# Spreading MoE routing weights over partitions: SBUF to SBUF transfers of fp32 rows in place of TensorE products with a 0/1 table

## Chip, cores and metric

One Trainium2 chip, the same program on 8 cores. Each core handles 512 tokens of its own (half of one batch row); no core talks to another. The metric is device time in microseconds of the slowest core for one execution. Lower is better.

## What is computed

A causal attention block (16 query heads, one shared key/value head, model width 256) with residual and layer norm, and then a mixture of 32 experts with residual and layer norm. The second half is what the change touches:

```python
x = _layernorm(x + _L0_attn_ref(x, Wq, Wk, Wv, Wo))
# router: softmax over 32 experts, top 8; four of the eight may be rerouted by similarity
combine = jnp.sum(one_hot(rerouted_indices, E) * routing_weights[..., None], axis=1)   # [tokens, 32]
def expert_step(y, params):
    wgu, wd, cw = params
    g, u = jnp.split(x @ wgu.T, 2, axis=-1)
    h = silu(g) * u                         # 96 hidden features per expert
    y = y + h @ wd.T * cw[:, None]          # cw: one weight per token for this expert
    return (y, None)
x = _layernorm(x + y)
```

All 32 experts are computed for every token; `combine` is zero where a token does not use the expert.

## The kernel before

**Layout.** In the expert part tokens lie along the free dimension (512 columns) and hidden features along the 128 partitions. The 32 x 96 = 3072 hidden features are cut into 24 chunks of 128 (`CHUNKS`), so a chunk holds features of two experts: 96 + 32, 64 + 64 or 32 + 96 rows. Products are done in fp32r in three passes of high and low parts (`passes`, L619 and the lines around it).

**Per chunk.** `gate_up` (TensorE, 24 matrix products of 512 columns at L619) makes gate and up in PSUM. `tanh` (ScalarE, L756) and `multiply` (VectorE, L978 and L984) make `bb`, the product silu(g) * u, in one of `NB` = 18 buffers. `weigh` (VectorE, L992) multiplies `bb` by `cwb`, the routing weights of the chunk: a tile of 128 partitions x 512 tokens, in which each row is the weight row of the expert that the feature belongs to. The result `hf` (3 buffers, `NHF`) is cut into a high part by ScalarE (L762) and a low part by GpSimd (L1113, first 8 chunks) or VectorE (L999, the other 16). `down` (TensorE, 12 products of 256 columns at L619, tiles `ring<-wd,hr`) adds the chunk into the output `y_ps`, which stays in PSUM over all 24 chunks.

**Where `cwb` comes from.** The combine weights `cw` (128 tokens x 4 slots x 32 experts, fp32) are cut by VectorE into three bf16 parts `cwp` (L957 to L966), turned by TensorE (L612) into `misc`, and copied by ScalarE (L749) into `cwT`, 96 partitions (3 parts x 32 experts) x 512 tokens in bf16. For each chunk one TensorE product (L648) of a 96 x 128 slice of the 0/1 table `sel` with `cwT` sums the three parts and writes the right row into each of the 128 rows of `cwb`, in a PSUM bank (`pv` and `misc` in turn). `sel` is 576 KB in DRAM and is loaded once by GpSimd's queue (L1118).

**Order.** All engines walk one list, `PLAN`. Its attention part comes from a small planner; the expert part is a plain loop over i (`make_plan`): gate and up of job i + 6, routing steps at i = 6, 7 and 15 (`"coefficients"`, `LAG - 1`), `weigh` of chunk i - 16 (`LAG`), `down` of chunk i - 19 (`DLAG`). So gate and up of all chunks end at i = 23 while weigh runs from i = 16 to 39 and down from i = 19 to 42: eight steps have gate, weigh and (from the fourth on) down; the last 16 have weigh and down alone. VectorE's routing steps are a generator, of which `ROUTE_SHARE` says how many pieces run inside each `multiply`. Expert weights come in pieces of 384 KB through three `stage` buffers; the first 11 are fetched from GpSimd's queue, the 13 later ones from SyncE's (SP) queue, each once the piece before it in its buffer has been cut. SP does nothing else in the expert part until it stores the output (L453).

Of the kernel before, what the change touches and what calls it, by code (L numbers as in the profile page):

```python
# [26 lines left out]
P = 128  # L27
# [15 lines left out]
PARTS = 3  # L43
# [28 lines left out]
NPR = 6  # L72
AHEAD = 6

RB = 3
# [173 lines left out]
def block_program(nc, xT, xo, Wqkv, Wo, gateT, guT, dT, sim, ident_d, iota_d, rankw_d, kab_d, krow_d, qrow_d,  # L249
                  signs_d, sel_d, out_d):  # L250
    with ExitStack() as ctx:
# [11 lines left out]
        ones, half_pow = sb("ones", [P, P]), sb("half_pow", [P, SLOTS])  # L263
        sel = sb("sel", [PARTS * E, CHUNKS * P], BF16)

# [6 lines left out]
        xr = [sb(f"xr{i}", [P, KC, NTOK], F32R) for i in range(2)]  # L272
        cwT = sb("cwT", [PARTS * E, NTOK], BF16)

# [23 lines left out]
        with ExitStack() as late:  # L298
            sbl = lambda name, shape, dt=F32: late.enter_context(nc.sbuf_tensor(name, shape, dt))
            bb = [sbl(f"bb{r}", [P, NTOK]) for r in range(NB)]  # L300
            th, ga = [sbl(f"th{r}", [P, NTOK]) for r in range(2)], [sbl(f"ga{r}", [P, NTOK]) for r in range(2)]
            hf = [sbl(f"hf{r}", [P, NTOK]) for r in range(NHF)]
            hr = [[sbl(f"hr{r}{i}", [P, NTOK], F32R) for i in range(2)] for r in range(NH)]

            with ExitStack() as routing_only:
                sbr = lambda name, shape, dt=F32: routing_only.enter_context(nc.sbuf_tensor(name, shape, dt))
                G = SLOTS
                nmax, esum, re = sbr("nmax", [P, G]), sbr("esum", [P, G]), sbr("re", [P, G])
                ex, probs = sbr("ex", [P, G, E]), sbr("probs", [P, G, E])
                top, idx, idxf = sbr("top", [P, G, TOPK]), sbr("idx", [P, G, TOPK], U32), sbr("idxf", [P, G, TOPK])  # L310
                wsum, wclip, winv, w8 = sbr("wsum", [P, G]), sbr("wclip", [P, G]), sbr("winv", [P, G]), sbr("w8", [P, G, TOPK])
                oh = sbr("oh", [P, G, TOPK, E])
                ohT, simrow = sbr("ohT", [P, G, P]), sbr("simrow", [P, G, SEL, E])
                prod = sbr("prod", [P, G, SEL, SEL, E])
                cand, best, keep = sbr("cand", [P, G * SEL, SEL]), sbr("best", [P, G * SEL]), sbr("keep", [P, G * SEL])
                eq, wt, wm = sbr("eq", [P, G * SEL, SEL]), sbr("wt", [P, G * SEL, SEL]), sbr("wm", [P, G * SEL])
                picked, moved = sbr("picked", [P, G * SEL, SEL]), sbr("moved", [P, G * SEL, SEL])
                move, added, coef = sbr("move", [P, G * SEL]), sbr("added", [P, G, SEL]), sbr("coef", [P, G, TOPK])
                prod2, cw, cwr = sbr("prod2", [P, G * TOPK, E]), sbr("cw", [P, G, E]), sbr("cwr", [P, G, E])
                cwp = sbr("cwp", [P, G, PARTS * E], BF16)  # L320
            r2, stats2, mv2 = sbl("r2", [P, SLOTS, D]), sbl("stats2", [P, SLOTS, 6]), sbl("mv2", [P, SLOTS, 2])
            veps2, rstd2 = sbl("veps2", [P, SLOTS]), sbl("rstd2", [P, SLOTS])
            ob = sbl("ob", [P, SLOTS, D])
# [8 lines left out]

        y_ps, cwb = [ring[n // 2][:, (n % 2) * D:(n % 2 + 1) * D] for n in range(SLOTS)], [pv, misc]

# [7 lines left out]
        kab_loaded, ident_loaded = sem("kab_loaded"), sem("ident_loaded")  # L342
        rows_loaded, masks_loaded, sel_loaded = sem("rows_loaded"), sem("masks_loaded"), sem("sel_loaded")
        late_loaded, sim_zero, sim_loaded = sem("late_loaded"), sem("sim_zero"), sem("sim_loaded")
# [15 lines left out]
        simrow_ready, prod_ready, coef_ready = sem("simrow_ready"), sem("prod_ready"), sem("coef_ready")  # L360
        prod2_ready, cwp_ready, cwT_ready = sem("prod2_ready"), sem("cwp_ready"), sem("cwT_ready")
        staged = [sem(f"staged{r}") for r in range(NSTAGE)]
        restaged = [sem(f"restaged{r}") for r in range(NSTAGE)]
        cut_high, low_cut = sem("cut_high"), {engine: sem(f"low_cut_{engine}") for engine in ("POOL", "DVE")}
        g_done, u_done, th_done, ga_done, bb_done = sem("g_done"), sem("u_done"), sem("th_done"), sem("ga_done"), sem("bb_done")
        cwb_done, h_done, hhi_done, d_done = sem("cwb_done"), sem("h_done"), sem("hhi_done"), sem("d_done")
        hlo_done, tail_lo_done, y_done = sem("hlo_done"), sem("tail_lo_done"), sem("y_done")
# [47 lines left out]
        with nc.Block() as block:  # L415

            @block.sync
            def _(sp):
# [27 lines left out]
                for n in range(1, len(CHAINS)):  # L446
                    maxima_rows(n)
                for k in range(len(EARLY_PIECES), len(PIECES)):
                    cut_done(sp, k - NSTAGE)
                    fetch(sp, k)  # L450
                for j in range(SLOTS):
# [5 lines left out]
            def _(pe):  # L457
# [137 lines left out]
                def route(step):  # L595
                    misc_read(MISC.index(("route", step)))
                    for g in range(G):
# [12 lines left out]
                        if step == "coefficients":  # L610
                            pe.wait_ge(cwp_ready, 1)
                            last = nc.tensor.matmul(misc[0:PARTS * E, slot(g)], cwp[:, g], identb[:], start=True, stop=True)  # L612
                    last.then_inc(misc_ready, 1)
# [9 lines left out]
                def gate_up(n):  # L623
# [9 lines left out]
                    for what, (dst, done, read) in enumerate(((g_ps[n % 2], g_done, ga_done), (u_ps[n % 2], u_done, bb_done))):  # L633
                        if n >= 2:
# [4 lines left out]
                               range(KC)).then_inc(done, 1)  # L639

                def weigh(k):

                    if k == 0:
                        pe.wait_ge(cwT_ready, 1)
                        pe.wait_ge(sel_loaded, 16)
                    if k >= 2:
                        pe.wait_ge(h_done, k - 1)
                    nc.tensor.matmul(cwb[k % 2][:], sel[:, k * P:(k + 1) * P], cwT[:], start=True, stop=True).then_inc(cwb_done, 1)  # L648

# [23 lines left out]
                for kind, *step in PLAN:  # L673
                    if kind == "ring":
                        maxima_unit(*step)
                    elif kind == "score":
                        scores(*step)
                    elif kind == "values":
                        values(*step)
                    elif kind == "finish" and step[2] == "PE":  # L680
                        finish(*step[:2])
                    elif kind == "route":
                        route(*step)
                    elif kind == "gate":
                        gate_up(*step)
                    elif kind == "weigh":
                        weigh(*step)
                    elif kind == "down":
                        down(*step)

            @block.scalar
            def _(act):
# [43 lines left out]
                def route(step):  # L736
# [11 lines left out]
                    if step == "coefficients":  # L748
                        nc.scalar.copy(cwT[:], misc[0:PARTS * E, :]).then_inc(cwT_ready, 1)  # L749

# [40 lines left out]
            def _(dve):  # L791
# [86 lines left out]
                def routing():  # L878
# [73 lines left out]
                    dve.wait_ge(prod2_ready, 1)  # L952
                    k = link(nc.vector.reduce_sum(cw[:], prod2[:].rearrange("p (g k) e -> p g e k", g=G), AX.X))
                    yield
                    then(k)

                    k = link(nc.vector.tensor_copy(cwp[:, :, 0:E], cw[:]))  # L957
                    yield
                    then(k)
                    k = link(nc.vector.tensor_tensor(cwr[:], cw[:], cwp[:, :, 0:E], ALU.subtract))  # L960
                    yield
                    then(k)
                    k = link(nc.vector.tensor_copy(cwp[:, :, E:2 * E], cwr[:]))
                    yield
                    then(k)
                    nc.vector.tensor_tensor(cwp[:, :, 2 * E:3 * E], cwr[:], cwp[:, :, E:2 * E], ALU.subtract).then_inc(cwp_ready, 1)  # L966

# [19 lines left out]
                def weigh(k):  # L987
                    dve.wait_ge(cwb_done, k + 1)
                    dve.wait_ge(bb_done, JOB_OF[k] + 1)
                    if k >= NHF:  # L990
                        low_done(dve, k - NHF)
                    nc.vector.tensor_tensor(hf[k % NHF][:], bb[k % NB][:], cwb[k % 2][:], ALU.mult).then_inc(h_done, 1)  # L992

# [64 lines left out]
            def _(pool):  # L1058
# [57 lines left out]
                for k in range(NSTAGE):  # L1116
                    fetch(pool, k)
                pool.dma_start(sel[:], sel_d).then_inc(sel_loaded, 16)  # L1118
                pool.wait_ge(set_up, 1)
# [19 lines left out]
INPUTS = ["xT", "xo", "Wqkv", "Wo", "gateT", "guT", "dT", "sim", "ident", "iota", "rankw", "kab", "krow", "qrow",  # L1139
          "signs", "sel"]  # L1140


def shape_constants():
# [14 lines left out]
    for row in range(CROWS):  # L1158
        qrow[row, row * HALF:(row + 1) * HALF] = 1
    expert = np.arange(CHUNKS * P) // FF  # L1160
    return {
# [4 lines left out]
        "signs": np.ascontiguousarray(np.concatenate([-np.eye(P, dtype=f), maskM, early, late], axis=1)),  # L1166
        "sel": (np.arange(PARTS * E)[:, None] % E == expert[None, :]).astype(f),
    }
# [70 lines left out]
```

## Time and profile before

| | us |
|---|---|
| median of 3 runs (lowest to highest) | 246.77 (244.38 to 247.13) |
| the profiled execution | 245.84 |
| span of its slowest core, core 2 | 243.8 |
| spans of the eight cores | 238.9 to 243.8 |
| TensorE busy in that span | 214.4 (88%) |
| VectorE / ScalarE / GpSimd busy | 155.2 / 105.2 / 78.9 |
| share of the chain that ended last | PE 74%, DVE 8%, issue 7%, DMA 5% |

The span runs from the first to the last instruction of the core; 2.0 us of the profiled execution lie outside it. Attention and projections fill roughly the first 130 us, the expert part the rest; weigh starts at 178 us and the epilogue (second layer norm and store) at 236 us. A matrix product's busy time overlaps its neighbours', so the chain of waits, which gives each its own share, is the better price of one.

### The profile page before, as it was taken

How to read it: one execution, taken by the hardware profiler on the slowest of the kernel's cores; microseconds unless marked ns; L12 is line 12 of the kernel's file. 1: busy time of each engine (PE TensorE's matmuls, PEld its weight loads, DVE VectorE, ACT ScalarE, POOL GpSimd, SP SyncE). 2: the span in 40 equal slices, each digit the busy share in tenths (PEclk: the TensorE clock that was granted, in tenths of full speed). 3: DMA queues.
4: the chain of work that ended last, by engine and by line, in shares of the span. 5: the costliest groups of instructions: out<-in, count | busy, mean ns of one | idle time of the engine just before them, and what ended most of it. 6: DMA issues, size and time to landing. Idle time of an engine off the chain costs nothing.

```text
span 243.8 us, 5542 instructions; the slowest of 8 cores (238.9 to 243.8 us)
## 1 busy us (share of the span) xinstructions
PE 214.4 (88%) x1632; PEld 149.1 (61%) x1632; DVE 155.2 (64%) x307; ACT 105.2 (43%) x196; POOL 78.9 (32%) x94
## 2 busy tenths in 40 slices
PE   0593978999999999999799979999699999999990
PEld 0452723454543344433789958877578888899980
DVE  0055585889979986200364875898555357798865
ACT  0164113547675856688223424443123423455410
POOL 0401253375557331000000235949024422533302
PEclk9997576999999999999999999999899999999996
DMA  6564897222323000320000040261400002020002
GB/s 93 168 98 104 182 213 192 67 70 67 89 65 115 0 5 0 108 92 0 3 3 3 0 132 0 60 184 32 115 0 0 3 1 62 7 65 0 3 0 87
DMA packets 9971, 15.15 MB, mean 62 GB/s; under 512 B 2349, under 2 KB 7085, under 8 KB 9944
## 3 DMA queue, kind: packets, MB, share of 16 engines
q1 hardware_dynamic: 7960, 9.16, 14.5%
q0 software_dynamic: 1584, 5.20, 9.0%
q10 hardware_dynamic: 400, 0.44, 0.7%
q8 instruction: 15, 0.25, 0.5%
q14 instruction: 12, 0.10, 0.1%
HBM read 13.53 MB, written 0.52 MB: 58 GB/s over the span
## 4 chain that ended last, share of the span: by engine, by line
PE 74%; DVE 8%; issue 7%; DMA 5%; ACT 2%; POOL 1%; DVEq 0%; POOLq 0%; ACTq 0%; SPq 0%
PE ring L619 17%; PE scored L619 16%; PE pv L549 10%; PE ring L500 7%; PE scored L527 7%; DMA wqkv<-in_Wqkv 3%; DMA qs<-mrow 2%; DVE mx L834 2%; PE scored L464 2%; PE scored L476 1%; PE misc L588 1%; PE pv L648 1%; PE ring L504 1%; PE misc L648 1%; PE scored L467 1%
## 5 line engine op out<-in xcount | busy, mean ns | idle before, releaser
L619 PE MATMUL scored<-xr,wg 128*128 128x512 f32 (+1 forms) x270 | 56.0, 359 | 0.8 <-issue 0.6
L834 DVE TENSOR_REDUCE mx<-ring 128x1 f32<-128x512 f32 (+1 forms) x80 | 52.5, 683 | 6.3 <-PE ring L504 3.5
L716 ACT ACTIVATE pr<-scored 128x512 f32<-128x512 f32 x72 | 41.0, 601 | 25.7 <-PE scored L527 11.2
L619 PEld LDWEIGHTS scored<-xr,wg 128*128 128x128 f32 x270 | 44.4, 193 | 7.8 <-issue 1.5
L619 PE MATMUL ring<-wd,hr 128*128 128x256 f32 x288 | 39.7, 295 | 0.2 <-DVE hr L999 0.2
L619 PEld LDWEIGHTS ring<-wd,hr 128*128 128x128 f32 x288 | 37.4, 191 | 0.9 <-issue 0.4
L500 PE MATMUL ring<-ks,qs 104*128 104x512 bf16 (+1 forms) x96 | 33.1, 379 | 1.5 <-DVE mx L834 1.0
L1084 POOL TENSOR_TENSOR wg<-stage,wg 128x768 fp32r<-128x768 f32 x16 | 29.1, 1829 | 16.3 <-ACT wg L770 16.1
L549 PE MATMUL pv<-pr,vs 128*32 128x128 f32 x576 | 29.3, 283 | 1.1 <-ACT pr L716 1.0
L978 DVE SCALAR_TENSOR_TENSOR ga<-th,scored 128x512 f32<-128x512 f32 (+1 forms) x30 | 17.3, 577 | 20.1 <-ACT th L756 19.8
L762 ACT CAST hr<-hf 128x512 fp32r<-128x512 f32 x24 | 14.9, 620 | 33.5 <-DVE hf L992 24.7
L756 ACT ACTIVATE th<-scored 128x512 f32<-128x512 f32 (+1 forms) x30 | 15.4, 513 | 27.4 <-PE scored L619 26.1
L527 PE MATMUL scored<-qs,ks 107*128 107x512 bf16 x64 | 22.8, 391 | 1.2 <-DMA qs<-mrow 1.2
L549 PEld LDWEIGHTS pv<-pr,vs 128*32 128x32 f32 x576 | 11.9, 108 | 18.9 <-issue 18.8
L1113 POOL TENSOR_TENSOR hr<-hf,hr 128x512 fp32r<-128x512 f32 x8 | 10.3, 1292 | 28.1 <-ACT hr L762 28.1
L619 PE MATMUL ring<-xr,wg 128*128 128x512 f32 (+1 forms) x90 | 19.1, 348 | 0.0
L500 PEld LDWEIGHTS ring<-ks,qs 104*128 104x128 bf16 x96 | 10.0, 105 | 13.7 <-issue 10.4
L1084 POOL TENSOR_TENSOR wd<-stage,wd 128x768 fp32r<-128x768 f32 x7 | 13.5, 1924 | 13.1 <-ACT wd L770 13.0
L770 ACT CAST wg<-stage 128x768 fp32r<-128x768 f32 x16 | 13.2, 831 | 9.4 <-DMA stage<-in_guT 9.3
L619 PEld LDWEIGHTS ring<-xr,wg 128*128 128x128 f32 x90 | 14.8, 189 | 2.3 <-issue 0.3
L504 PE MATMUL ring<-signs,identb 128*128 128x128 bf16 x64 | 15.5, 249 | 0.0
L999 DVE TENSOR_TENSOR hr<-hf,hr 128x512 fp32r<-128x512 f32 x16 | 14.2, 887 | 0.3 <-ACT hr L762 0.3
(159 smaller groups left out, 223.5 us busy)
## 6 DMA issues: line engine op xcount, KB each, us to landing
stage<-in_guT POOLq DMA_DIRECT2D x8, 384.0 KB, 4.7
stage<-in_guT SPq DMA_DIRECT2D x8, 384.0 KB, 3.4
stage<-in_dT SPq DMA_DIRECT2D x5, 384.0 KB, 3.2
qs<-qp SPq DMA_DIRECT2D x24, 64.0 KB, 2.6
stage<-in_dT POOLq DMA_DIRECT2D x3, 384.0 KB, 3.5
xt<-in_xT SPq DMA_DIRECT2D x2, 512.0 KB, 8.1
sel<-in_sel POOLq DMA_DIRECT2D x1, 576.0 KB, 12.0
x_own<-in_xo SPq DMA_DIRECT2D x1, 512.0 KB, 5.3
```

The costliest lines, as they stand in the source:

```text
L500: last = nc.tensor.matmul(bank[:, col:col + keys], qs[0:XROWS, a * HH + h, slot(j)], ks[0:XROWS, k0:k0 + keys], start=True, stop=not diag)
L504: last = nc.tensor.matmul(bank[:, own:own + P], identb[:], maskM, start=False, stop=True)
L527: last = nc.tensor.matmul(view, keys, qs[0:MROWS, h0:h0 + STRIPS, slot(j)], start=True, stop=kb < 2 * j)
L549: last = nc.tensor.matmul(dst, vs[:, kb, :], src, start=(kb == 0 and i == 0), stop=late_only)
L619: last = nc.tensor.matmul(dst, lhs(a, c), rhs(b, c), start=(first and i == 0), stop=(stop and i == len(pairs) - 1))
L716: nc.scalar.activation(pr[x % NPR][:], scored[x % RB][:], ACT.Exp, scale=SCALE).then_inc(exp_done, 1)
L756: nc.scalar.activation(th[n % 2][:, t0:t1], g_ps[n % 2][:, t0:t1], ACT.Tanh, scale=0.5).then_inc(th_done, 1)
L762: nc.scalar.copy(hr[k % NH][0][:], hf[k % NHF][:]).then_inc(hhi_done, 1)
L834: nc.vector.tensor_reduce(dst, bank[:, 0:len(unit) * keys].rearrange("p (n k) -> p n k", k=keys), AX.X, ALU.max).then_inc(ring_free, 1)
L978: nc.vector.scalar_tensor_tensor(ga[n % 2][:, now], th[n % 2][:, now], 1.0, g_ps[n % 2][:, now], ALU.add, ALU.mult).then_inc(ga_done, 1)
L999: nc.vector.tensor_tensor(hr[k % NH][1][:], hf[k % NHF][:], hr[k % NH][0][:].bitcast(F32), ALU.subtract).then_inc(tail_lo_done, 1)
L1084: nc.gpsimd.tensor_tensor(low, stage[k % NSTAGE][:], high.bitcast(F32), ALU.subtract).then_inc(low_cut["POOL"], 1)
```

## The change

Three bf16 parts, table and product per chunk go. `cw` stays fp32, is turned by an fp32 transpose into `cwT` of 32 partitions (one row of 2 KB per expert), and for every chunk SP issues two transfers from SBUF to SBUF. Each reads one row of `cwT`, one partition, again and again by a step of zero and writes it to 96, 64 or 32 partitions of one of three `cwb` buffers (`NCW`), now in SBUF. `broadcast(k)` first waits until chunk k - 3 has been weighed. VectorE's weigh waits for both transfers (32 increments) in place of the TensorE product, and reads `bb` and `cwb` both from SBUF.

```diff
+NCW = 3
-        sel = sb("sel", [PARTS * E, CHUNKS * P], BF16)
+        cwb = [sb(f"cwb{r}", [P, NTOK]) for r in range(NCW)]
-        cwT = sb("cwT", [PARTS * E, NTOK], BF16)
+        cwT = sb("cwT", [E, NTOK])
...
-                for k in range(len(EARLY_PIECES), len(PIECES)):
-                    cut_done(sp, k - NSTAGE)
-                    fetch(sp, k)
+
+                def broadcast(k):
+
+                    if k >= NCW:
+                        sp.wait_ge(h_done, k - NCW + 1)
+                    row, stop = k * P, (k + 1) * P
+                    while row < stop:
+                        e = row // FF
+                        end = min((e + 1) * FF, stop)
+                        sp.dma_start(cwb[k % NCW][row - k * P:end - k * P], cwT[e:e + 1].unsqueeze(1).to_broadcast([1, end - row, NTOK])).then_inc(cwb_loaded[k % NCW], 16)
+                        row = end
+
+                for kind, *step in PLAN:
+                    if kind == "cut" and step[1] != "ACT" and len(EARLY_PIECES) <= step[0] + NSTAGE < len(PIECES):
+                        cut_done(sp, step[0])
+                        fetch(sp, step[0] + NSTAGE)
+                    elif kind == "route" and step[0] == "coefficients":
+                        sp.wait_ge(cwT_ready, 1)
+                        for k in range(NCW):
+                            broadcast(k)
+                    elif kind == "weigh" and step[0] + NCW < CHUNKS:
+                        broadcast(step[0] + NCW)
...
-                            pe.wait_ge(cwp_ready, 1)
-                            last = nc.tensor.matmul(misc[0:PARTS * E, slot(g)], cwp[:, g], identb[:], start=True, stop=True)
+                            pe.wait_ge(cw_ready, 1)
+                            last = nc.tensor.transpose(misc[0:E, slot(g)], cw[:, g], ident[:])
...
-                def weigh(k):
-
-                    if k == 0:
-                        pe.wait_ge(cwT_ready, 1)
-                        pe.wait_ge(sel_loaded, 16)
-                    if k >= 2:
-                        pe.wait_ge(h_done, k - 1)
-                    nc.tensor.matmul(cwb[k % 2][:], sel[:, k * P:(k + 1) * P], cwT[:], start=True, stop=True).then_inc(cwb_done, 1)
-
...
-                        nc.scalar.copy(cwT[:], misc[0:PARTS * E, :]).then_inc(cwT_ready, 1)
+                        nc.scalar.copy(cwT[:], misc[0:E, :]).then_inc(cwT_ready, 1)
...
-                    k = link(nc.vector.reduce_sum(cw[:], prod2[:].rearrange("p (g k) e -> p g e k", g=G), AX.X))
-                    yield
-                    then(k)
-
-                    k = link(nc.vector.tensor_copy(cwp[:, :, 0:E], cw[:]))
-                    yield
-                    then(k)
-                    k = link(nc.vector.tensor_tensor(cwr[:], cw[:], cwp[:, :, 0:E], ALU.subtract))
-                    yield
-                    then(k)
-                    k = link(nc.vector.tensor_copy(cwp[:, :, E:2 * E], cwr[:]))
-                    yield
-                    then(k)
-                    nc.vector.tensor_tensor(cwp[:, :, 2 * E:3 * E], cwr[:], cwp[:, :, E:2 * E], ALU.subtract).then_inc(cwp_ready, 1)
+                    nc.vector.reduce_sum(cw[:], prod2[:].rearrange("p (g k) e -> p g e k", g=G), AX.X).then_inc(cw_ready, 1)
...
                 def weigh(k):
-                    dve.wait_ge(cwb_done, k + 1)
+                    rows = 2 * 16
+                    dve.wait_ge(cwb_loaded[k % NCW], rows * (k // NCW + 1))
                     dve.wait_ge(bb_done, JOB_OF[k] + 1)
                     if k >= NHF:
                         low_done(dve, k - NHF)
-                    nc.vector.tensor_tensor(hf[k % NHF][:], bb[k % NB][:], cwb[k % 2][:], ALU.mult).then_inc(h_done, 1)
+                    nc.vector.tensor_tensor(hf[k % NHF][:], bb[k % NB][:], cwb[k % NCW][:], ALU.mult).then_inc(h_done, 1)
...
-                pool.dma_start(sel[:], sel_d).then_inc(sel_loaded, 16)
```

The queue of SP from its last loads of gate and up weights to the output, before (`stage` holds pieces of expert weights; `guT` gate and up, `dT` down):

```order
L413 DMA stage<-in_guT 128x768 x8
L413 DMA stage<-in_dT 128x768 x5
L453 DMA out<-ob 128x256 x4
```

and after the change (line numbers are those of the changed kernel):

```order
L413 DMA stage<-in_guT 128x768 x8
L413 DMA stage<-in_dT 128x768 x3
L457 DMA cwb<-cwT 96x1x512
L457 DMA cwb<-cwT 32x1x512
L457 DMA cwb<-cwT 64x1x512 x2
...
L457 DMA cwb<-cwT 96x1x512 x2
L457 DMA cwb<-cwT 32x1x512
L413 DMA stage<-in_dT 128x768
...
L413 DMA stage<-in_dT 128x768
...
L472 DMA out<-ob 128x256 x4
```

48 transfers `cwb<-cwT` stand in the queue; the last two loads of down weights lie between them, behind the transfers of chunks 9 and 12.

TensorE around the turn of the coefficients and the first weighs, before:

```order
L612 MATMUL misc<-identb,cwp 96x128 x4
L619 MATMUL scored<-xr,wg 128x512 x12
L648 MATMUL pv<-cwT,sel 128x512
L619 MATMUL scored<-xr,wg 128x512 x6
L619 MATMUL ring<-xr,wg 128x512 x6
L648 MATMUL misc<-cwT,sel 128x512
...
L648 MATMUL pv<-cwT,sel 128x512
L619 MATMUL ring<-wd,hr 128x256 x12
L648 MATMUL misc<-cwT,sel 128x512
L619 MATMUL ring<-wd,hr 128x256 x48
```

and after:

```order
L631 MATMUL misc<-ident,cw 32x128 x4
L638 MATMUL scored<-xr,wg 128x512 x18
L638 MATMUL ring<-xr,wg 128x512 x6
...
L638 MATMUL ring<-wd,hr 128x256 x240
```

The 24 products with `sel` are gone; gate, up and down products keep their order, so that the last 20 chunks' down products (240) stand in one row.

## Rows read from the trace of the kernel before

**Rows 1.** the page, busy time by engine, and 40 slices of the span; clock in tenths of full

```profile
PE 214.4 (88%) x1632; PEld 149.1 (61%) x1632; DVE 155.2 (64%) x307; ACT 105.2 (43%) x196; POOL 78.9 (32%) x94
...
PEclk9997576999999999999999999999899999999996
```

**Rows 2.** chain that ended last, end of the expert part: start, length, engine and line

```profile
226.38 0.23 PE pv L648
226.61 1.42 PE ring L619 x12
228.03 0.23 PE misc L648
228.27 1.42 PE ring L619 x12
```

**Rows 3.** operations on tile cwT (duration ns min/median/max, first and last start)

```profile
L648 PE MATMUL pv<-cwT,sel x12: 390/390/640, 177.5 to 229.5; 96*128 96x512 bf16 x12
L648 PE MATMUL misc<-cwT,sel x12: 390/390/391, 180.7 to 231.2; 96*128 96x512 bf16 x12
```

**Rows 4.** timeline around the coefficients (start, length, engine, line, [idle before <- releaser])

```profile
167.05 2.08 DVE L953 TENSOR_REDUCE cw<-prod 128x128 f32<-128x1024 f32 x1 [0.78 <-POOL prod L1105]
168.64 1.52 PE L619 MATMUL ring<-xr,wg 128*128 128x512 f32 x6
172.31 0.60 PE L612 MATMUL misc<-identb,cwp 128*96 128x128 bf16 x4 [2.15 <-DVE cwp L966]
173.01 0.58 ACT L749 CAST cwT<-misc 96x512 bf16<-96x512 f32 x1 [3.45 <-PE misc L612]
178.45 0.68 DVE L992 TENSOR_TENSOR hf<-bb,pv 128x512 f32<-128x512 f32 x1
```

**Rows 5.** chain and timeline: first transfer of maxima (qs<-mrow); four fp32 transposes (chain)

```profile
32.94 5.22 DMA qs<-mrow
...
38.29 0.59 PE L527 MATMUL scored<-qs,ks 107*128 107x512 bf16 x1 [1.18 <-DMA qs<-mrow]
...
47.95 0.63 PE misc L579 x4
```

**Rows 6.** DMA issues of the whole kernel: queue, count, KB each, median us to landing

```profile
qs<-qp SPq DMA_DIRECT2D x24, 64.0 KB, 2.6
stage<-in_dT SPq DMA_DIRECT2D x5, 384.0 KB, 3.2
sel<-in_sel POOLq DMA_DIRECT2D x1, 576.0 KB, 12.0
out<-ob SPq DMA_DIRECT2D x4, 128.0 KB, 1.9
qs<-in_qrow POOLq DMA_DIRECT2D x1, 128.0 KB, 3.6
ks<-in_krow POOLq DMA_DIRECT2D x1, 22.0 KB, 5.2
```

**Rows 7.** issue of the transfers qs<-qp and of two narrow loads

```profile
L429 SPq DMA_DIRECT2D qs<-qp x24: 550/551/910, 12.9 to 28.5; - x24
...
9.35 0.82 POOL L1060 DMA_DIRECT2D qs<-in_qrow  x1 [8.65 <-DMA xt<-in_xT]
10.16 0.56 POOL L1061 DMA_DIRECT2D ks<-in_krow  x1
```

**Rows 8.** busy time, PEclk, DMA share and GB/s while qs<-qp run alone

```profile
16.00:18.00 2.00, 2.00 (x8) 1.22 (x7) 1.09 (x2) 1.11 (x2) 0.00 (x0) 1.00 0.39 98
20.00:22.00 2.00, 0.00 (x0) 0.00 (x0) 1.16 (x3) 1.04 (x3) 0.00 (x0) 0.74 0.39 99
22.00:24.00 2.00, 1.28 (x7) 1.31 (x7) 0.75 (x1) 0.47 (x1) 0.70 (x2) 0.50 0.41 102
```

**Rows 9.** timeline at the end: last weighs, low part, last down products, epilogue

```profile
231.22 6.09 PE L619 MATMUL ring<-wd,hr 128*128 128x256 f32 x48
231.82 0.69 DVE L992 TENSOR_TENSOR hf<-bb,misc 128x512 f32<-128x512 f32 x1 [0.36 <-PE misc L648]
232.65 0.62 ACT L762 CAST hr<-hf 128x512 fp32r<-128x512 f32 x1 [1.03 <-DVE hf L992]
233.44 0.69 DVE L999 TENSOR_TENSOR hr<-hf,hr 128x512 fp32r<-128x512 f32 x1 [0.34 <-ACT hr L762]
...
240.30 1.88 SPq L453 DMA_DIRECT2D out<-ob  x4
```

More of the change, by code:

```diff
@@ L249, in block_program @@
 def block_program(nc, xT, xo, Wqkv, Wo, gateT, guT, dT, sim, ident_d, iota_d, rankw_d, kab_d, krow_d, qrow_d,
-                  signs_d, sel_d, out_d):
+                  signs_d, out_d):
     with ExitStack() as ctx:
@@ L318, in block_program @@
                 move, added, coef = sbr("move", [P, G * SEL]), sbr("added", [P, G, SEL]), sbr("coef", [P, G, TOPK])
-                prod2, cw, cwr = sbr("prod2", [P, G * TOPK, E]), sbr("cw", [P, G, E]), sbr("cwr", [P, G, E])
-                cwp = sbr("cwp", [P, G, PARTS * E], BF16)
+                prod2, cw = sbr("prod2", [P, G * TOPK, E]), sbr("cw", [P, G, E])
             r2, stats2, mv2 = sbl("r2", [P, SLOTS, D]), sbl("stats2", [P, SLOTS, 6]), sbl("mv2", [P, SLOTS, 2])
@@ L331, in block_program @@
         buf = lambda tiles, j: tiles[j == LAST]
-        y_ps, cwb = [ring[n // 2][:, (n % 2) * D:(n % 2 + 1) * D] for n in range(SLOTS)], [pv, misc]
+        y_ps = [ring[n // 2][:, (n % 2) * D:(n % 2 + 1) * D] for n in range(SLOTS)]
         q_ps = [[scored[0][:, 0:QSPAN], scored[1][:, 0:QSPAN]], [pv[:, 0:QSPAN], misc[:, 0:QSPAN]]]
@@ L342, in block_program @@
         kab_loaded, ident_loaded = sem("kab_loaded"), sem("ident_loaded")
-        rows_loaded, masks_loaded, sel_loaded = sem("rows_loaded"), sem("masks_loaded"), sem("sel_loaded")
+        rows_loaded, masks_loaded = sem("rows_loaded"), sem("masks_loaded")
         late_loaded, sim_zero, sim_loaded = sem("late_loaded"), sem("sim_zero"), sem("sim_loaded")
@@ L360, in block_program @@
         simrow_ready, prod_ready, coef_ready = sem("simrow_ready"), sem("prod_ready"), sem("coef_ready")
-        prod2_ready, cwp_ready, cwT_ready = sem("prod2_ready"), sem("cwp_ready"), sem("cwT_ready")
+        prod2_ready, cw_ready, cwT_ready = sem("prod2_ready"), sem("cw_ready"), sem("cwT_ready")
         staged = [sem(f"staged{r}") for r in range(NSTAGE)]
@@ L365, in block_program @@
         g_done, u_done, th_done, ga_done, bb_done = sem("g_done"), sem("u_done"), sem("th_done"), sem("ga_done"), sem("bb_done")
-        cwb_done, h_done, hhi_done, d_done = sem("cwb_done"), sem("h_done"), sem("hhi_done"), sem("d_done")
+        cwb_loaded, h_done, hhi_done, d_done = [sem(f"cwb_loaded{r}") for r in range(NCW)], sem("h_done"), sem("hhi_done"), sem("d_done")
         hlo_done, tail_lo_done, y_done = sem("hlo_done"), sem("tail_lo_done"), sem("y_done")
@@ L685, in _ @@
                         gate_up(*step)
-                    elif kind == "weigh":
-                        weigh(*step)
                     elif kind == "down":
@@ L1139 @@
 INPUTS = ["xT", "xo", "Wqkv", "Wo", "gateT", "guT", "dT", "sim", "ident", "iota", "rankw", "kab", "krow", "qrow",
-          "signs", "sel"]
+          "signs"]
 def shape_constants():
@@ L1159, in shape_constants @@
         qrow[row, row * HALF:(row + 1) * HALF] = 1
-    expert = np.arange(CHUNKS * P) // FF
     return {
@@ L1166, in shape_constants @@
         "signs": np.ascontiguousarray(np.concatenate([-np.eye(P, dtype=f), maskM, early, late], axis=1)),
-        "sel": (np.arange(PARTS * E)[:, None] % E == expert[None, :]).astype(f),
     }
```

## Prediction

> **What bounds the kernel now.** I read the page first: TensorE is busy for 88% of the span, VectorE for 64%, DMA little, and the granted clock is 0.9 or more of full in all slices after the first fifth but the last [rows 1]. Then the chain that ended last. At the end of the expert part it is TensorE alone, in a pattern of 1.42 us (the 12 down products of a chunk) and 0.23 us (the product that spreads the weights of a later chunk), 1.65 us a chunk [rows 2]. The tile view of `cwT` shows 24 such spreading products [rows 3]; busy time counts 0.39 us for one, the chain 0.23, and the chain's is what the time gets back. Then the timeline at the coefficients: TensorE ends its gate and up work at 170.16 (168.64 + 1.52), and waits 2.15 us for the last of the bf16 parts before it turns them at 172.31; `cwT` is there at 173.59, and the first weigh runs at 178.45 [rows 4]. So the weights are ready some 5 us before they are first used. Last the DMA views, since the change moves the spreading there: which transfers go into few partitions, how fast, and when they land [rows 5 to 8].
>
> **The change, part by part.**
>
> *TensorE's products go.* 24 x 0.23 = 5.5 us of the chain [rows 2, 3], as long as TensorE stays the bound.
>
> *The bf16 parts go.* `cw` is ready at 169.13 (167.05 + 2.08), before TensorE asks at 170.16, so its 2.15 us wait goes [rows 4]. The four transposes are fp32 now: four such took 0.63 us in the chain [rows 5], where the bf16 ones ended after 0.60 [rows 4]; I add 0.3 for the fuller form and count 1.8 us gained. `cwT` is then ready at 173.6 - 1.8 = 171.8.
>
> *The table's load goes.* `sel` took 12.0 us to land [rows 6]. Beside it the small transfer of maxima issued at 32.94 took 5.22 us, where much larger ones land in 2.6 [rows 5, 6]; TensorE waited 1.18 us for it [rows 5]. I count that wait as gained, 1.2 us (from nothing, if the loads around it fill the gap, to 2.6): `cwT` ready at 170.6.
>
> *VectorE.* Weigh reads its second operand from SBUF in place of PSUM: 0.68 us as before [rows 4]. The low part, which reads two SBUF operands too, takes 0.69 us at the end [rows 9], so I take no change. What it lacks in cover: VectorE and GpSimd both idle a third of the time or more [rows 1].
>
> *48 transfers come.* This is the term that decides. A chunk needs 128 rows of 2 KB = 262 KB, read from two partitions, one per expert, in two transfers. Issue is small: a transfer from SBUF to SBUF cost SP 0.55 us [rows 7], two 1.1 us a chunk, beside the transfers themselves. The trace has no transfer that reads one partition for many. The bounds of the transport are far apart:
> - Fast end: while `qs<-qp` ran alone, the DMA engines moved 98 GB/s at a busy share of 0.39 [rows 8], 250 GB/s for full engines. 262 KB then takes 1.05 us, and a chunk lands about 2.6 us after issue, as those transfers do [rows 6]. That needs a single partition to feed all engines at once.
> - Slow end: those same transfers put 98 GB/s into 16 partitions, 6 GB/s each. If that were all that one partition gives, a chunk took 43 us. But SP's issue paces them (0.55 of each 0.67 us), so more was open.
> - Nearest row: the loads into the fewest partitions. `qs<-in_qrow` puts 128 KB into 8 partitions and `ks<-in_krow` 22 KB into 11 others; both count on one semaphore. Issued from 9.35 on, the second landed at 10.16 + 5.2 = 15.36 [rows 6, 7], 6.0 us for 153,600 bytes, though 384 KB over 128 partitions take 3.2 us [rows 6]. So narrow transfers are slow here, 26 GB/s with all fixed time, 33 GB/s if 1.3 us of fixed time go off (384 KB land in 3.2 us and 128 KB in 1.9 [rows 6], 1.3 us for 256 KB more, so 0.65 for 128 KB and about 1.3 for none). I read it as a limit of the few SBUF partitions, and not of the engines.
>
> I take 27 GB/s for one source partition, low between these two since one partition should not give more than eight: 262 KB / 27 GB/s = **9.7 us a chunk**. Three buffers don't help, as the transfers that stand beside each other read the same or neighbouring partitions and share that limit.
>
> [...]
>
> *The sum.* From `cwT` at 170.6, 2.0 us until bytes flow and the last has landed (the fixed 1.3 us and SP's 0.55). Then 24 chunks x 9.7 = 232.8 us of transport. VectorE needs 0.7 us a chunk and TensorE at most 4.4, so nothing else is the bound: the 5.5 us taken off TensorE are lost in its waits. From the last landing to the end: weigh, high part and low part, 231.82 to 234.13, is 2.3 us [rows 9]; at most 18 of the 48 last down products are left, 18 x 0.12 = 2.2 us; from the end of the products at 237.31 to the end of the span 243.8 are 6.5 us [rows 9]. That is 11.0; TensorE with little work ran at half clock [rows 8], which doubles the products: 13.2. Span 170.6 + 2.0 + 232.8 + 13 = 418.4, and 2.0 outside it as now (245.84 less 243.8): **420 us**. In general the time is 187.6 + 24 T with T the transport of a chunk. The profiled execution before, 245.84, is 0.4% under the median 246.77; against a change of this size that is nothing. At T = 2.4 us the change breaks even.
>
> **What is late behind the stall.** VectorE's queue has weigh of chunk k ahead of the next gate multiplies, so gate and up stall too from chunk 0 on, and TensorE works in short pieces. The two last loads of down weights stand behind the transfers of chunks 9 and 12 in SP's queue; 3.2 us each [rows 6], wanted many chunks later: nothing.
>
> **Rivals.**
>
> *The transfers are hidden, and it gets faster.* If reads of one partition are not limited and T is 1 to 2 us, a buffer's round is two issues (1.1), 2.6 to land and 0.7 of weigh, 4.4 us over three buffers: 1.5 us a chunk, about TensorE's 1.42. The time is then 245.8 - 5.5 - 1.8 - 1.2 = 237.3 us. For it: 16 DMA engines are idle in the expert part, and 64 KB transfers land in 2.6 us. Against it: the narrow loads. It decides wherever T is under 2.4 us, 107 GB/s from one partition, more than 16 written partitions ever took [rows 8]. [...]
>
> *A partition gives more than I take, yet too little.* If the 98 GB/s into 16 partitions were a limit of their own groups and one partition could give half of it, T is 262 / 49 = 5.3 us: 315 us. What speaks for it is that those transfers were paced by their issue, so I know only what they reached.
>
> *Slower still.* If reading one row again and again gets half of what I take (13.5 GB/s), T is 19.4 us and the time 653 us. No row asks for it; the 6 GB/s a partition leaves room for it.
>
> **How the numbers follow.** My forecast, T from 8.5 to 12 us (392 to 476 us): 0.55. T from 4.3 to 8.5 or 12 to 13 us, the second rival's cases: 0.25. Hidden or nearly: 0.17, of which 0.15 faster than 1% and 0.02 within 1% (about what a measurement here can tell from no change). Slower than 500 us: 0.03. The range from 290 (T = 4.3) to 500 (T = 13.0) holds the first two, 0.80. Faster 0.15, same 0.02, slower 0.83.
>
> **What would show it.** Right: in the new profile `cwb<-cwT` takes some 10 us or more from issue to landing; VectorE's idle time before `hf` is ended by DMA, about 9 us a chunk; DMA moves near 27 GB/s in the whole weigh stage at a high busy share, since engines wait on reads; TensorE's share falls to about half and its clock with it; weigh comes every 9.7 us on average. The removal of `sel` would show as a `qs<-mrow` of under 5.22 us and no 2.15 us wait before the transposes. Wrong: transfers landing in under 4 us with weigh every 1.5 us at the end (the first rival), or a steady period clearly off 9.7 us, which would be the rate of one partition mis-sized.

## The result, and the profile after

| | before | after |
|---|---|---|
| median, us | 245.83 (4 runs) | 395.63 (394.95 to 396.30, 4 runs) |
| ratio, 95% interval | | 1.610 (1.598 to 1.621) |
| span of the slowest core | 243.8 | 394.4 |
| spans of the eight cores | 238.9 to 243.8 | 390.1 to 394.4 |

The kernel is 150 us slower: 420 was predicted, with 290 to 500 as the range. In some executions the cores of one die show a lower granted clock and run some per cent longer; the times, medians and ratios below leave such executions out, unless the text says that it gives the profiled execution. The page of the profile after, busy time, slices and chain:

```profile
PE 244.1 (62%) x1608; PEld 174.4 (44%) x1608; DVE 151.6 (38%) x303; ACT 104.7 (27%) x196; POOL 77.4 (20%) x93
...
PEclk9956899999999999997686686655555555665556
DMA  6557223300300021478888888888898887988941
GB/s 151 89 148 187 59 82 83 83 3 2 122 2 2 2 81 37 123 99 27 27 37 27 38 29 27 36 66 27 73 32 36 27 27 36 28 33 31 27 17 53
...
SPq 49%; PE 36%; DMA 6%; issue 3%; DVE 3%; ACT 2%; DVEq 0%; POOLq 0%; ACTq 0%
```

TensorE fell from 88% [rows 1] to 62%. A slice is 9.9 us. From the 19th slice (177.5 us) on the DMA engines are busy for eight tenths and more in nearly all slices until shortly before the last weigh at 382 us, and yet most of them show 27 to 38 GB/s. In [rows 8] a busy share of 0.39 went with 98 GB/s, and at that pace 34 GB/s, the mean from 177.5 to 382 us, would need a share of 0.14 and not the 0.87 that it has (an estimate): most of the busy time moves no bytes at that pace. A busy share read without the GB/s beside it would look like a full machine. The chain that ended last, TensorE's before, is now led by SP's queue (SPq, 49%). The granted clock reads five or six tenths in most slices of that stage (0.60 in the mean from 177.5 to 382 us): TensorE works in short pieces between waits.

The DMA issues of `cwb` and the tile view (duration in ns min/median/max, first and last start; idle time before in us):

```profile
cwb<-cwT SPq DMA_DIRECT2D x16, 192.0 KB, 14.9
cwb<-cwT SPq DMA_DIRECT2D x16, 128.0 KB, 15.7
cwb<-cwT SPq DMA_DIRECT2D x16, 64.0 KB, 16.0
...
L457 SPq DMA_DIRECT2D cwb<-cwT x48: 590/4716/7189, 170.5 to 366.6; - x48
L988 DVE TENSOR_TENSOR hf<-bb,cwb x24: 691/692/693, 183.3 to 382.0; 128x512 f32<-128x512 f32 x24
...
  DMA cwb<-cwT: 162.7, 24
```

Every one of the 24 weighs waited for its transfers, 162.7 us in all. A transfer lands 15 to 16 us after its issue, three buffers deep. And SP's issue itself lasted 4.7 us in the median, where one such issue took 0.55 us before [rows 7]. What holds it no view shows.

VectorE's weighs in order of time, those of chunks 0 and 2 and then of chunks 18 to 22:

```profile
183.30 0.69 DVE L988 TENSOR_TENSOR hf<-bb,cwb 128x512 f32<-128x512 f32 x1 [9.82 <-DMA cwb<-cwT]
...
201.24 0.69 DVE L988 TENSOR_TENSOR hf<-bb,cwb 128x512 f32<-128x512 f32 x1 [4.85 <-DMA cwb<-cwT]
...
340.54 0.69 DVE L988 TENSOR_TENSOR hf<-bb,cwb 128x512 f32<-128x512 f32 x1 [8.72 <-DMA cwb<-cwT]
350.15 0.69 DVE L988 TENSOR_TENSOR hf<-bb,cwb 128x512 f32<-128x512 f32 x1 [8.32 <-DMA cwb<-cwT]
356.00 0.69 DVE L988 TENSOR_TENSOR hf<-bb,cwb 128x512 f32<-128x512 f32 x1 [4.56 <-DMA cwb<-cwT]
365.96 0.69 DVE L988 TENSOR_TENSOR hf<-bb,cwb 128x512 f32<-128x512 f32 x1 [8.66 <-DMA cwb<-cwT]
375.65 0.69 DVE L988 TENSOR_TENSOR hf<-bb,cwb 128x512 f32<-128x512 f32 x1 [8.40 <-DMA cwb<-cwT]
```

This is the row pattern to look at: 9.6 to 10.0 us from one to the next, and 5.9 at 356.00. 262 KB in 9.6 us are 27.3 GB/s. Three chunks use four experts, that is four neighbouring rows of `cwT`, and from the second such group on the short step is the one to the last chunk of a group: 6.5, 5.7, 6.3, 5.9 and 6.4 us at chunks 5, 8, 17, 20 and 23 (7.7 at chunk 14; from 252 to 300 us, where the last two loads of weights run, the steps are uneven and chunk 11 has no short one). The first group has nothing ahead of it that it could overlap: from `cwT` at 170.43 to the weigh of chunk 2 at 201.24 are 30.8 us, 2.0 us of start and 3 x 9.6. The seven groups behind it take (382.04 - 201.24) / 7 = 25.8 us each, 3.0 us less than 3 x 9.6. So at each change of group some 3 us of transport overlap (an estimate from these times); how, no view shows. Over the whole stage it is (382.04 - 183.30) / 23 = 8.64 us a chunk, 30 GB/s.

The small gains, in the timeline at the coefficients and at the first scores (to be held against [rows 4] and [rows 5]):

```profile
167.80 1.52 PE L638 MATMUL ring<-xr,wg 128*128 128x512 f32 x6
169.16 0.60 PE L631 MATMUL misc<-ident,cw 128*32 128x128 f32 x4
169.85 0.58 ACT L757 COPY cwT<-misc 32x512 f32<-32x512 f32 x1 [1.14 <-PE misc L631]
...
36.92 0.63 PE L546 MATMUL scored<-qs,ks 107*128 107x512 bf16 x1
```

The 2.15 us wait is gone and the fp32 transposes took 0.60 us, no longer than the bf16 ones; `cwT` is ready at 170.43. The first scores start at 36.92, where before they started at 38.29 after 1.18 us of waiting: without the table's load the maxima, issued at 32.95, have landed within 4.0 us, where before they took 5.22 [rows 5].

### The profile page after: what moved, and what is told of

It reads as the page before. It is cut to its first block, busy times and chain, and to the rows that moved or that the text cites. A ratio compares the mean times of both kernels' runs of the same rounds, so it can differ in the third digit from the quotient of the medians.

```text
span 394.4 us, 5531 instructions; the slowest of 8 cores (390.1 to 394.4 us)
## 1 busy us (share of the span) xinstructions
PE 244.1 (62%) x1608; PEld 174.4 (44%) x1608; DVE 151.6 (38%) x303; ACT 104.7 (27%) x196; POOL 77.4 (20%) x93
## 4 chain that ended last, share of the span: by engine, by line
SPq 49%; PE 36%; DMA 6%; issue 3%; DVE 3%; ACT 2%; DVEq 0%; POOLq 0%; ACTq 0%
SPq L457 46%; PE scored L638 8%; PE pv L568 6%; PE ring L519 5%; PE scored L546 4%; DMA cwb<-cwT 4%; PE ring L638 3%; SPq L413 3%; DMA wqkv<-in_Wqkv 2%; DVE mx L842 1%; PE scored L483 1%; PE scored L495 1%; PE misc L607 1%; PE ring L523 1%; PE scored L486 1%
## 5 line engine op out<-in xcount | busy, mean ns | idle before, releaser
L638 PE MATMUL ring<-wd,hr 128*128 128x256 f32 x288 | 61.0, 389 | 105.2 <-DVE hr L995 90.4
L638 PEld LDWEIGHTS ring<-wd,hr 128*128 128x128 f32 x288 | 57.1, 294 | 110.4 <-issue 109.6
L988 DVE TENSOR_TENSOR hf<-bb,cwb 128x512 f32<-128x512 f32 x24 | 16.6, 692 | 162.7 <-DMA cwb<-cwT 162.7
L638 PE MATMUL scored<-xr,wg 128*128 128x512 f32 (+1 forms) x270 | 60.7, 379 | 20.1 <-DVE ga L973 19.6
L638 PEld LDWEIGHTS scored<-xr,wg 128*128 128x128 f32 x270 | 47.4, 205 | 29.0 <-issue 21.8
L1080 POOL TENSOR_TENSOR wd<-stage,wd 128x768 fp32r<-128x768 f32 x7 | 12.7, 1818 | 89.8 <-ACT wd L778 89.8
L638 PE MATMUL ring<-xr,wg 128*128 128x512 f32 (+1 forms) x90 | 22.8, 395 | 0.0
L638 PEld LDWEIGHTS ring<-xr,wg 128*128 128x128 f32 x90 | 17.3, 217 | 3.2 <-issue 0.2
## 6 DMA issues: line engine op xcount, KB each, us to landing
cwb<-cwT SPq DMA_DIRECT2D x16, 192.0 KB, 14.9
```

Source lines behind the costliest of these rows:

```text
L638: last = nc.tensor.matmul(dst, lhs(a, c), rhs(b, c), start=(first and i == 0), stop=(stop and i == len(pairs) - 1))
L1080: nc.gpsimd.tensor_tensor(low, stage[k % NSTAGE][:], high.bitcast(F32), ALU.subtract).then_inc(low_cut["POOL"], 1)
```

## The experiments

The theory: one source partition, or a few neighbouring ones, can deliver only about 27 GB/s, whoever asks. The expectations call what sets this rate a port; no view shows what it is, only the rate. The rivals: volume or form of SBUF to SBUF transfers; a fixed cost per row or transfer; latency that too few buffers hide.

**Another source, all else the same.**

```diff
-    cwT[e:e + 1].unsqueeze(1).to_broadcast([1, end - row, NTOK])
+    x1T[row - k * P:end - k * P, 0]
```

> Each row of cwb is filled from the same partition of x1T instead of from one row of cwT: same transfers, rows, bytes and waits, but 128 source partitions. (The output is not the reference's: the routing weights are replaced by other numbers.) Theory A, the read of few SBUF partitions is the limit: transfers land in under 4 us and the time falls to the hidden rival's 237 us (235 to 242). Rival B, the limit is the volume or form of SBUF to SBUF transfers on SP's queue, whatever the source: stays near 396 us.

Measured: 242.64 us (2 runs), ratio 0.987 (0.975 to 0.999). The rows of its tile view and of its DMA issues:

```profile
L457 SPq DMA_DIRECT2D cwb<-x1T x48: 496/570/1501, 171.7 to 225.9; - x48
...
  DMA cwb<-x1T: 4.6, 5
...
cwb<-x1T SPq DMA_DIRECT2D x16, 192.0 KB, 2.5
```

The same 48 transfers of the same size land in 2.5 us or less instead of 15, and the issue is back at 0.57 us. So neither volume nor queue is at fault, but where the bytes come from. The time lies just above the 235 to 242 us that were expected for this theory; the runs without transport below say why.

**Sixteen source partitions.**

```diff
-    (two transfers a chunk, each from one partition of cwT)
+    sp.dma_start(cwb[k % NCW][:], x1T[0:16, 0].unsqueeze(1).to_broadcast([16, 8, NTOK])).then_inc(cwb_loaded[k % NCW], 16)
...
-    rows = 2 * 16
+    rows = 16
```

> One transfer a chunk that reads 16 neighbouring partitions of x1T, each 8 times. (Routing weights replaced by other numbers.) If the limit belongs to a group of partitions that share a port (0 to 15 would be four such groups, 4 x 27 GB/s = 109 GB/s): 2.4 us a chunk against TensorE's 1.42 in the last 16 chunks, so 237 + 16 x 1.0 = 253 us (247 to 258). If every single partition gives 27 GB/s by itself (437 GB/s for 16): hidden, 237 us.

Measured: 255.92 us (2 runs), 1.041 (1.028 to 1.054). Its DMA issues, the first and the last of the last seven weighs, and the busy time of that stretch (PE, PEld, DVE, ACT, POOL, PEclk, DMA share, GB/s):

```profile
cwb<-x1T SPq DMA_DIRECT2D x24, 256.0 KB, 6.6
...
226.40 0.91 DVE L983 TENSOR_TENSOR hf<-bb,cwb 128x512 f32<-128x512 f32 x1 [1.34 <-DMA cwb<-x1T]
...
242.26 0.69 DVE L983 TENSOR_TENSOR hf<-bb,cwb 128x512 f32<-128x512 f32 x1 [1.27 <-DMA cwb<-x1T]
...
226.00:242.00 16.00, 11.08 (x75) 10.39 (x74) 9.23 (x12) 4.45 (x7) 2.57 (x2) 0.89 0.88 95
```

The last seven weighs start 2.6 us apart (226.40 to 242.26, six steps), 99 GB/s from 16 partitions. That is only 6.2 GB/s for each, though one or two together gave 27 above; so the limit is not a partition's own, but that of a group of them. Four groups of four at 25 GB/s fit (an estimate; the four are those of the short steps above). It is also the 98 GB/s of [rows 8], this time with SP issuing only one transfer of 0.54 us in every 2.6.

**Half the bytes.** `cwT` and `cwb` declared as `BF16`, nothing else.

> cwT and cwb in bf16, so rows of 1 KB: as many transfers and rows, half the bytes. (Rounds the routing weights to bf16.) Theory A, bytes through the source's port: transport per chunk halves from 8.6 to 4.3 us, 395.6 - 24 x 4.3 = 292 us. Rival, a fixed cost per row or per transfer: stays near 396 us.

Measured: 286.25 us (1 run). Its weighs in the tile view:

```profile
L988 DVE TENSOR_TENSOR hf<-bb,cwb x24: 684/692/1327, 178.7 to 271.1; 128x512 f32<-128x512 f32 x24
```

The first weigh at 178.69 and the last at 271.07 give 4.02 us a chunk against 8.64. So it is bytes that cost; a fixed cost per row or transfer would have kept the time near 396 us.

**Neighbouring experts in different groups.**

```diff
-    cwT[e:e + 1]
+    cwT[e % 8 * 4 + e // 8:e % 8 * 4 + e // 8 + 1]
...
-    "iota": ... np.arange(E, dtype=f)
+    "iota": ... placed().astype(f)
...
-    "sim": a["L0_ffn_similarity"]
+    "sim": a["L0_ffn_similarity"][placed()][:, placed()]
```

> Expert e's row of cwT lies on partition 4 (e mod 8) + e div 8 (by another order of the table iota and of the similarity rows, no device work), so neighbouring experts are in different groups of four partitions; result unchanged. Theory A with groups: the overlap that after shows only at every third chunk (6.3 to 6.5 us between weighs instead of 9.6, where the next four experts begin) comes at every chunk: about 6.5 us a chunk, 395.6 - 24 x 2.1 = 345 us (320 to 360). If each partition has its own limit and groups mean nothing, or if the engines take rows strictly in turn without overlap: stays near 396 us.

Measured: 324.18 us (2 runs), 1.319 (1.303 to 1.335): 71 us won by nothing but the place of 32 rows. Its weighs and their waits:

```profile
L988 DVE TENSOR_TENSOR hf<-bb,cwb x24: 691/692/694, 182.1 to 310.7; 128x512 f32<-128x512 f32 x24
...
DVE hf L988 <- DMA cwb<-cwT: 91.3, 24, 8.6
```

From the first weigh (182.06) to the last (310.66) it is 5.59 us a chunk, about as short as the shortest steps of the changed kernel. So the transport of different groups does overlap, but not fully: 262 KB in 5.59 us are 46.9 GB/s, and three chunks in flight read four or five groups, while the run with 16 partitions, four groups, moved a chunk in 2.6 us. What keeps it at 5.59 us no run here shows.

**Two buffers instead of three** (`NCW = 2`).

> The changed kernel with two cwb buffers instead of three; result unchanged. Theory A, throughput of the source's port: as one transfer is always under way, 396 to 405 us. Rival, latency: a transfer takes 15 us to land and three buffers hide a third of it each, so two make the period 1.5 times as long: 395.6 + 12 x 8.6 = 499 us.

Measured: 400.51 us (1 run), 8.82 us a chunk. Latency is excluded, which would have given 499 us. At 27.3 GB/s a transfer of 64 KB takes 2.4 us by itself and one of 192 KB 7.2 (an estimate), so half or more of the 15 to 16 us to landing in the changed kernel goes to the transfers beside and ahead of it. More than three buffers were not tried.

**Through DRAM.**

```diff
+    cw_d = nc.dram_tensor("cw_d", (E, NTOK), F32).ap()
...
     sp.wait_ge(cwT_ready, 1)
+    sp.dma_start(cw_d, cwT[:]).then_inc(cw_stored, 16)
+    sp.wait_ge(cw_stored, 16)
...
-    cwT[e:e + 1].unsqueeze(1).to_broadcast(...)
+    cw_d[e:e + 1].unsqueeze(1).to_broadcast(...)
```

> cwT (64 KB) is stored to DRAM once and the same 48 transfers read their rows from there; result unchanged. Theory A: DRAM has no such port, so the transport runs at the engines' pace (the 384 KB loads reach about 200 GB/s, 1.3 us a chunk) and the time comes near 237 us, at most 242 us, under the kernel before. If reading one 2 KB row again and again is slow wherever it lies: far over 250 us.

Measured: 247.9 us, 1.009 (1.005 to 1.013). Its issues and waits:

```profile
cwb<-cw_d SPq DMA_DIRECT2D x16, 192.0 KB, 3.1
cwb<-cw_d SPq DMA_DIRECT2D x16, 128.0 KB, 3.0
cw_d<-cwT SPq DMA_DIRECT2D x1, 64.0 KB, 3.7
...
DVE hf L992 <- DMA cwb<-cw_d: 10.8, 7, 4.6
PE ring L642 <- DVE hr L999: 4.5, 4, 2.1
```

Reading the same row again and again is not slow in itself, from DRAM it lands in 3.0 to 3.1 us: nearly all of the 150 us are back. But I had expected at most 242 us, and it is 6 more. The transfers are still waited for at seven weighs, 10.8 us. A buffer's round of two issues of 0.58, 3.0 to land and 0.7 of weigh is 4.9 us, over three buffers 1.6 us a chunk (an estimate), which leaves no slack against TensorE's 1.42 us in the last 16 chunks. The cost of weigh's second SBUF operand, priced below, comes on top.

**The rest of the change, priced.** First with the transfers of chunks 0 to 2 only:

> Only the transfers of the first three chunks are made; later chunks reuse those buffers. (Wrong routing weights from chunk 3 on.) It measures what the rest of the change saves. By the terms of the prediction: 245.8 - 5.5 (TensorE's 24 products) - 1.8 (no wait for bf16 parts) - 1.2 (no load of the table beside the maxima) = 237.3 us, and nothing slower from weigh reading two SBUF operands. If those gains are not on the path that sets the end, it stays at 244 to 246 us.

Measured: 260.8 us (2 runs), 1.059 (1.053 to 1.065), well over both. This run does not price the rest of the change: its first transfers still go at the narrow source's pace, and weigh 0 to 2 stand in VectorE's queue ahead of everything behind them. Their waits in the profiled execution, itself 265.06 us long:

```profile
DVE hf L988 <- DMA cwb<-cwT: 20.7, 3, 10.0
```

That is 20.7 us, enough for the whole surplus of 18 us over the run with own partitions. So the run was repeated with the first three chunks filled from their own partitions, and once more with weigh reading a PSUM bank:

```diff
-    nc.vector.tensor_tensor(hf[k % NHF][:], bb[k % NB][:], cwb[k % NCW][:], ALU.mult)
+    nc.vector.tensor_tensor(hf[k % NHF][:], bb[k % NB][:], pv[:], ALU.mult)
```

> The change with its transport taken away: only the first three chunks are filled, each row from its own partition (as in the run with own partitions), later chunks reuse the buffers. (Wrong routing weights.) It prices the rest of the change: if the three gain terms of the prediction are right and nothing else costs, 237.3 us. If weigh's second SBUF operand collides with GpSimd's subtractions of weights (which took up to 9.7 us in the run that spread once), it stays above that, 239 to 245 us.

> As the run before it, but weigh reads a PSUM bank (pv) instead of cwb, as the kernel before did. (Wrong routing weights.) If the gain terms are right: 237.3 us. Against the run with the SBUF operand it shows the cost of that operand alone: 0 by the prediction, 1 to 5 us by the theory of a collision between VectorE and GpSimd.

Measured: 242.9 us, 0.989 (0.986 to 0.993), and 239.51 us, 0.974 (0.970 to 0.977). The multiplications of both (SBUF operand, then PSUM operand):

```profile
L988 DVE TENSOR_TENSOR hf<-bb,cwb x24: 678/684/2340, 175.4 to 227.0; 128x512 f32<-128x512 f32 x24
```

```profile
L988 DVE TENSOR_TENSOR hf<-bb,pv x24: 671/676/689, 175.8 to 225.0; 128x512 f32<-128x512 f32 x24
```

The median is nearly the same, but with two SBUF operands some take up to 2.34 us, and the longest with one takes 0.69. There are three long ones in the run with the SBUF operand, at 211.19, 216.45 and 221.72, and each starts within 0.1 us behind a subtraction of a weight piece by GpSimd. The first:

```profile
211.10 1.87 POOL L1080 TENSOR_TENSOR wd<-stage,wd 128x768 fp32r<-128x768 f32 x1 [4.00 <-ACT wd L778]
211.19 2.33 DVE L988 TENSOR_TENSOR hf<-bb,cwb 128x512 f32<-128x512 f32 x1
```

It ends 0.55 us after GpSimd does, as if it had waited for it. The second SBUF operand costs 3.4 us of the time; that it is this collision rests on those three instructions and on the absence of any such one with the PSUM operand. The gain of all the rest, without it and without transport, is 0.026 of 246.1, 6.5 us.

**The table's load, and a version that beats both.** The load alone, moved in the kernel before:

```diff
                     if k + NSTAGE < len(EARLY_PIECES):
                         cut_done(pool, k)
                         fetch(pool, k + NSTAGE)
+                    if k + NSTAGE == len(EARLY_PIECES):
+                        pool.dma_start(sel[:], sel_d).then_inc(sel_loaded, 16)
...
-                pool.dma_start(sel[:], sel_d).then_inc(sel_loaded, 16)
```

> The kernel before with only the load of the table sel moved behind the early loads of weights on GpSimd's queue. It measures the term of the table's load alone: 1.2 us less (TensorE's wait for the first maxima), ratio 0.995 (0.989 to 1.0). If the load cost nothing: ratio 1.000.

Measured: 244.6 us, 0.993 (0.990 to 0.996). And with the turn of the coefficients one step later:

```diff
-    routes = {6: "nearest", 7: "similar", LAG - 1: "coefficients"}
+    routes = {6: "nearest", 7: "similar", LAG: "coefficients"}
```

> The kernel before, result unchanged, with the table's load moved behind the early loads of weights and the turn of the coefficients one step later (i = 16 instead of 15, still ahead of the first weigh), so that TensorE does not wait 2.15 us for the last bf16 part but about 1.1 us for ScalarE's copy. Gain of the table 1.6 us as measured, of the later turn 1.0: 246.6 - 2.6 = 244.0 us, ratio 0.989 (0.985 to 0.994). If the later turn only moves the wait: ratio 0.993.

Measured: 242.7 us, 0.985 (0.982 to 0.988), the best kernel here with unchanged result. Its timeline at the first weigh:

```profile
173.53 0.58 ACT L749 CAST cwT<-misc 96x512 bf16<-96x512 f32 x1 [1.40 <-PE misc L612]
174.36 0.38 PE L648 MATMUL pv<-cwT,sel 96*128 96x512 bf16 x1 [0.92 <-ACT cwT L749]
```

TensorE waits 0.92 us for ScalarE's copy in place of the 2.15 us for VectorE's parts. That is 1.2 us less, and yet the later turn brought 0.0086 of the time, 2.1 us. The granted clock can account for the rest. In the kernel before, core 2 ran the first 12 products behind its 2.15 us of idle time in 4.38 us of the chain and the next such 12 in 2.75; the rows of 176 to 178 us are those of the kernel before and of this one:

```profile
173.29 4.38 PE scored L619 x12
...
181.10 2.75 PE scored L619 x12
...
176.00:178.00 2.00, 2.00 (x6) 1.19 (x6) 0.81 (x2) 0.00 (x0) 0.00 (x0) 0.51 0.00 0
...
176.00:178.00 2.00, 2.00 (x10) 1.46 (x9) 0.69 (x1) 0.91 (x2) 1.30 (x1) 1.00 0.00 0
```

The clock fell to 0.51 behind that wait, which cost another 1.6 us. In the profile before all eight cores wait 2.14 to 2.16 us, and the clock falls in cores 2, 4 and 6, the three longest (0.50 to 0.54 in the lowest 2 us of each; 243.2 to 243.8 us long); it stays at 1.00 in the other five, which take 241.6 at most. In this run's profile, with 0.92 us, it is 1.00 from 172 to 182 us in all eight. The two small idle stretches that the change happened to remove can be had without it.

## Why the prediction was right, step by step, and where it was off

- **The term that decides** held, with its mechanism: one or two neighbouring source partitions give 27 GB/s together, which the longer steps show (262 KB in 9.6 us), and swapping the source alone takes the whole loss away. The number itself was luck in good part. It had been read from the late landing of two narrow loads of [rows 6, 7], which are writes; that reads behave alike was an inference, borne out. But those rows do not show the rate of one group. The two loads go to partitions 96 to 103 and 96 to 106 (the second goes to 11 that include the first's 8, not to "11 others"), so to three groups, if these go by four there too, and at the 25 GB/s a group of the run with 16 partitions they could have moved some 75 GB/s (an estimate), far more than the 26 to 33 that were read. Other time was in their landing. The load `rankw<-in_rankw` of 2.0 KB took 5.6 us in the kernel before and 5.0 in the changed one, about as long as the 22 KB did. The table's load can be a part: without it, or with it later, the second narrow load lands in 4.3 to 4.9 us instead of 5.2 in eleven of the twelve other profiles, though in 5.5 in the run that spread once. No run shows the fixed 1.3 us by which 26 GB/s became 33.
- **"Three buffers don't help, as the transfers that stand beside each other ... share that limit"** failed in part. Where four experts end and the next four begin, the transfers beside each other belong to different groups and overlap. The mean was 8.64 us a chunk where I had 9.7, near the lower end of the 8.5 to 12 us that I gave most of the chance. In the formula 187.6 + 24 T that is 395.0 us, against 395.6 measured: the whole miss of 24 us is this term, some 21 us of it from seven overlaps of 3.0 us and 2 us from 9.6 in place of 9.7.
- **The rest of the formula** held: `cwT` ready at 170.43 (predicted 170.6), first weigh at 183.30 (182.3), last weigh to end of span 12.4 us (about 13 from the last landing). The 2.0 us of start were counted from the 1.3 us of fixed time, which no run shows by itself; measured are 30.8 us for the first three chunks, 2.0 more than 3 x 9.6.
- **SP's issue** at 0.55 us was wrong, 4.7 us in the median. It did not change the time, since SP had nothing else that was urgent: the two late loads of weights sat in a held queue, and none of TensorE's waits behind 165 us was for weights.
- **VectorE: "I take no change"** was wrong by 3.4 us, hidden here behind the transport. The row I used, 0.69 us of the low part, was one that ran while GpSimd was idle; the trace before had a low part of 2.1 us in its timeline (at 210.88 us), which I passed over.
- **The gain terms**: 1.2 us for the table's load, measured 1.6. All three together 8.5 us, measured 6.5. The other two were not tried apart, but the profiles show what was left out of both. The wait for the coefficients was worth more than 1.8 us, since in core 2 1.6 us of low clock (0.51) went with it. And with its products gone TensorE runs into a wait of 2.0 us for GpSimd's low part, which the kernel before has not, and into low clock behind it. The first three rows are from the run with the PSUM operand, the last is from the kernel before:

```profile
204.63 2.58 PE L638 MATMUL ring<-wd,hr 128*128 128x256 f32 x16 [1.98 <-POOL hr L1109]
...
204.63 24.77 PE ring L638 x192
...
207.00:208.00 1.00, 1.00 (x6) 1.00 (x6) 1.00 (x3) 0.00 (x0) 0.00 (x0) 0.50 0.17 12
...
207.00:208.00 1.00, 1.00 (x10) 0.93 (x9) 0.31 (x1) 1.00 (x2) 0.33 (x1) 1.00 0.21 80
```

  The 192 down products of the last 16 chunks take 24.8 us where 16 x 1.42 are 22.7. Put together: 5.5 + 2.15 + 1.6 + 1.6 gained, 2.0 + 2.1 lost, 6.8 us against 6.5 measured (an estimate, from one profile of each kernel). Seven of the eight cores of that run have the 2.0 us wait and the low clock behind it; core 3, which waits 1.4 us, keeps the clock at 1.00 and is the shortest with 233.9 us, the others taking 235.8 to 237.4.
- **The first rival**, hidden transfers at 237.3 us, would have been right in kind with a wide source, but not in size: 242.6 us, for the two reasons above. What bound this kernel was the measured 27.3 GB/s of a source of one or two rows.

## What to carry to other kernels

Before handing a broadcast over partitions to the DMA engines, count the groups of partitions that the source spans: in these runs the rate went with them, 27.3 GB/s from one or two neighbouring rows and 99 from 16. The same bytes from 128 partitions or from DRAM landed five to six times sooner (192 KB in 2.5 and 3.1 us, against 14.9). A spreading product of 0.23 us on the bound engine was the cheaper way, and moving the table's load and the turn of the coefficients, two edits of a few lines, gave 1.5%.

## What the runs showed that was not expected

- The transfer instruction on SP's queue is not a constant 0.55 us: with the rows of `cwT` as the source it lasted 4.7 us in the median and up to 7.2, and what stands behind it in the queue is issued that much later.
- The DMA busy share was 0.87 at 34 GB/s from 177.5 to 382 us, and 0.39 at 98 GB/s in [rows 8]: here the busy share said nothing of the bytes moved without the GB/s beside it.
- The place of a row among the partitions changed the time of a whole kernel from 396 to 324 us with no device work added.
- A wait of about 2 us on TensorE cost more than itself in this kernel: in the profiled core of each run, 1.6 to 2.1 us went to products at a granted clock of 0.50 to 0.51 behind it (so in three of eight cores behind the 2.15 us wait, in seven behind that of 2.0), while the 0.92 us wait had no such tail.
